# Cross-attention with a gate: the gate's value part summed in PSUM, probabilities divided before they are turned

## The chip, the cores and the metric

One core of a Trainium2 chip runs the whole program. The metric is the device time of one execution in microseconds (us), as the median of several runs; lower is better. TensorE is called PE below (PEld for its weight loads), VectorE DVE, ScalarE ACT, GpSimd POOL and SyncE SP.

## The reference

Sixteen batches, each with 512 query rows `q` and 77 context rows `k = v`, all of width 512. Everything is float32.

```
qp = q @ Wq + bq
kp = k @ Wk + bk
vp = v @ Wv + bv
w = softmax(qp @ kp.T / sqrt(512))
x = w @ vp
gate = concat(qp, x) @ Wg + bg
x = x * mask * sigmoid(gate)
return x + q
```

## The kernel before

**Two parts.** A preparation (to about 119 us) turns weights and context into three things: `mt`, per batch a matrix that takes rows of q straight to scores; the product Wq·Wg1 in `ws`, which takes rows of q straight to their part of the gate; and, per context row, the value (`v`) and the value times the lower half of Wg (`vg`), stored in `v_dram`. To keep float32 accuracy at the speed of the fp32r type, operands are split in a high and a low part (HI, LO), and a product is three matmuls, HI·HI, HI·LO and LO·HI (`PRODUCTS`).

**The loop** runs over NT = 64 tiles of 128 query rows, four for each batch. PE's program for step n is written out by hand: `main(n, (0, 1))`, `attend(n - 2)`, `main(n, (2,))`, `turn_probs(n - 1)`, `main(n, (3,))`. The engines take their instructions in the order of their own program and wait on semaphores (`wait_ge`).

- `main(n)` (L410, matmuls at L427) is 24 matmuls of 296 columns: 4 chunks of the width, 3 products, 2 halves h. Each half is one PSUM bank with 39 scores, one column left over, and 256 columns of the gate's x part. `main_ps` has two pairs of banks (4, 5 and 0, 1), used in turn.
- `softmax_max(n)` on DVE takes the scores out of PSUM (`sc`, L744) and finds their maximum (L747). `exps(n)` on ACT makes the probabilities, not yet divided, in `prob` (L579 with the row sums, then L581). `x_part(n)` on ACT (L570) copies the gate's x part from PSUM into `gx`; `main(n + 2)`, which reuses the banks, waits for that copy.
- `row_factors(n)` on DVE takes the reciprocal of the row sums (`rinv`, L753) and multiplies it by half the mask (`out_factor`, L757).
- `turn_probs(n)` on PE (L440) transposes `prob`, as soon as the exponentials are done. `high_probs(n)` on ACT (L590, L592) and `low_probs(n)` on DVE (L762) split the result into `wT`.
- `attend(n)` on PE is four matmuls of 512 columns: two for the gate's value part into `vgate_ps` (banks 2 and 3 in turn, L454 and L455), two for the attention itself into bank 6 (L460, L461). The first operand has 128 rows, the second 125 (`K_B`).
- `gate(n)` on DVE (L768): gx = vgate_ps · rinv + gx. `tanh_tile(n)` on ACT (L602): tanh(gx / 2), from which the sigmoid follows. `product(n)` on DVE (L776): (tanh + 1) · attn_ps. `output(n)` on DVE (L790): product · out_factor + the rows of x, which is then stored.

**Order on the other engines.** DVE in step n: `softmax_max(n-1)`, in step 1 alone the copy of the x weights into `ws[1]` (L803), `output(n-3)`, `gate(n-2)`, `row_factors(n-1)`, `product(n-2)`, `low_probs(n-1)`. ACT in step n: `x_part(n-1)`, `exps(n-1)`, one chunk of the next batch's split (`split_x`, L610), `tanh_tile(n-2)`, `high_probs(n-1)`; in the last full step `high_probs` comes before `tanh_tile` and `low_probs` before `product`.

Of the kernel before, what the change touches and what calls it, by code (L numbers as in the profile page):

```python
# [8 lines left out]
ACT = mybir.ActivationFunctionType  # L9
# [76 lines left out]
def build(nc, io):  # L86
    with ExitStack() as es:
# [11 lines left out]
        main_ps, vgate_ps, attn_ps, turn_ps = [psum[:, 4:6], psum[:, 0:2]], bank[2:4], bank[6], bank[7]  # L99
# [19 lines left out]
        gx = sb("gx", D0 + 7424, [P, 3, D])  # L119
# [35 lines left out]
        out_factor = sb("out_factor", H0 + 2896, [P, T])  # L155
# [29 lines left out]
        main_done, sc_made, gx_made = sem("main_done"), sem("sc_made"), sem("gx_made")  # L185
        negmax_made, exp_made, rinv_made, factor_made = sem("negmax_made"), sem("exp_made"), sem("rinv_made"), sem("factor_made")
        turned, prob_zeroed = sem("turned"), sem("prob_zeroed")
        wT_zeroed, wT_hi, wT_dup, wT_lo = sem("wT_zeroed"), sem("wT_hi"), sem("wT_dup"), sem("wT_lo")
        vgate_done, pre_made = sem("vgate_done"), sem("pre_made")
# [155 lines left out]
        def _(pe):  # L345
# [64 lines left out]
            def main(n, chunks):  # L410

                b, q = n // T, slice(n % T * P, (n % T + 1) * P)
                ps = main_ps[n % 2]
                if chunks[0] == 0:
                    pe.wait_ge(mt_placed, b + 1)
                    if n == 0:
                        pe.wait_ge(job_drained, max(last_in_bank(4), last_in_bank(5)))
                    elif n == 1:
                        pe.wait_ge(job_drained, max(last_in_bank(0), last_in_bank(1)))
                    else:  # L420
                        pe.wait_ge(gx_made, n - 1)
                for c in chunks:
                    if n % T == 0:
                        pe.wait_ge(xT_lo, b * C + c + 1)
                    for s, m in PRODUCTS:
                        for h in range(2):
                            last = pe.matmul(ps[:, h, 0:HN], xT[b % 2][:, s, c, q], ws[b % 2][:, m, c, h, :],  # L427
                                             start=(c == 0 and (s, m) == PRODUCTS[0]), stop=(c == C - 1 and (s, m) == PRODUCTS[2]))
                if chunks[-1] == C - 1:
                    last.then_inc(main_done, 1)  # L430

            def turn_probs(n):
                pe.wait_ge(exp_made, 2 * (n + 1))
# [8 lines left out]
            def attend(n):  # L442
# [6 lines left out]
                if n >= 2:  # L449
                    pe.wait_ge(pre_made, n - 1)  # L450
                else:
                    pe.wait_ge(job_drained, last_in_bank(2 + n))
                ps = vgate_ps[n % 2]
                pe.matmul(ps[:, :], wT[:, 0, q], v[:, 0, D:2 * D], start=True, stop=False)  # L454
                pe.matmul(ps[:, :], wT[0:K_B, 1, q], v[0:K_B, 1, D:2 * D], start=False, stop=True).then_inc(vgate_done, 1)  # L455
# [34 lines left out]
        def _(act):  # L490
# [74 lines left out]
            def x_part(n):  # L565
                act.wait_ge(main_done, n + 1)
                act.wait_ge(sc_made, n + 1)
                if n >= 3:
                    act.wait_ge(tanh_made, n - 2)
                act.activation(gx[:, n % 3, :].rearrange("p (h n) -> p h n", h=2), main_ps[n % 2][:, :, HK + 1:HN], ACT.Copy).then_inc(gx_made, 1)  # L570

            def exps(n):
# [4 lines left out]
                if n >= T:  # L577
                    act.wait_ge(rinv_made, n - T + 1)
                act.activation(prob[:, i, 0:S], sc[:, i, 0:S], ACT.Exp, bias=neg, scale=-1.0,  # L579
# [14 lines left out]
            def tanh_tile(n):  # L594
                act.wait_ge(pre_made, n + 1)
# [6 lines left out]
                act.activation(tanh_sb[:, n % 2, :], gx[:, n % 3, :], ACT.Tanh, scale=0.5).then_inc(tanh_made, 1)  # L602
# [9 lines left out]
            for n in range(1, NT + 2):  # L612
                if n < NT:
                    x_part(n - 1)
                    exps(n - 1)
                elif n == NT:
                    exps(n - 1)
                    x_part(n - 1)
# [12 lines left out]
        def _(dve):  # L631
# [104 lines left out]
            def softmax_max(n):  # L736
# [7 lines left out]
                dve.scalar_tensor_tensor(sc[:, i, :].rearrange("p (h k) -> p h k", h=2), main_ps[i][:, :, 0:HK], -SCALE,  # L744
# [4 lines left out]
            def row_factors(n):  # L749
# [5 lines left out]
                if n == 0:  # L755
                    dve.wait_ge(half_made, 1)
                dve.tensor_scalar(out_factor[:, t], rinv[:, t], half_mask[:, n:n + 1], None, ALU.mult).then_inc(factor_made, 1)  # L757
# [5 lines left out]

            def gate(n):
                dve.wait_ge(vgate_done, n + 1)
                dve.wait_ge(gx_made, n + 1)
                dve.wait_ge(rinv_made, n + 1)
                dve.scalar_tensor_tensor(gx[:, n % 3, :], vgate_ps[n % 2][:, :], rinv[:, n % T:n % T + 1], gx[:, n % 3, :],  # L768
                                         ALU.mult, ALU.add).then_inc(pre_made, 1)
# [9 lines left out]
            def output(n):  # L779
# [9 lines left out]
                dve.wait_ge(factor_made, n + 1)  # L789
                dve.scalar_tensor_tensor(out_sb[:, t, :], prod_sb[:, n % 2, :], out_factor[:, t:t + 1],  # L790
# [6 lines left out]
            for n in range(1, NT + 3):  # L797
# [6 lines left out]
                if n == NT + 1:  # L804
                    gate(n - 2)
                if n >= 3:
                    output(n - 3)
                if 2 <= n <= NT:
                    gate(n - 2)
                if n <= NT:  # L810
                    row_factors(n - 1)
# [98 lines left out]
```

## Time and profile before

| | us |
|---|---|
| median of 3 runs (403.69 to 404.24) | 404.05 |
| the profiled execution | 403.37 |
| its span, first to last instruction | 401.6 |
| PE busy in the span | 392.1 |
| DVE busy | 268.6 |
| ACT busy | 230.2 |
| POOL busy | 134.0 |

The profile is of one execution, whose own time differs a little from the median; durations below are from it. A busy share is a mean over the whole span, and matmuls are pipelined: the duration of one is longer than its distance to the next. What a matmul costs in a row of matmuls is read from the chain of waits, or as the length of a stretch divided by the number in it.

### The profile page before, as it was taken

How to read it: one execution, taken by the hardware profiler on the slowest of the kernel's cores; microseconds unless marked ns; L12 is line 12 of the kernel's file. 1: busy time of each engine (PE TensorE's matmuls, PEld its weight loads, DVE VectorE, ACT ScalarE, POOL GpSimd, SP SyncE). 2: the span in 40 equal slices, each digit the busy share in tenths (PEclk: the TensorE clock that was granted, in tenths of full speed). 3: DMA queues.
4: the chain of work that ended last, by engine and by line, in shares of the span. 5: the costliest groups of instructions: out<-in, count | busy, mean ns of one | idle time of the engine just before them, and what ended most of it. 6: DMA issues, size and time to landing. Idle time of an engine off the chain costs nothing.

```text
span 401.6 us, 7363 instructions
## 1 busy us (share of the span) xinstructions
PE 392.1 (98%) x2386; PEld 359.9 (90%) x2386; DVE 268.6 (67%) x647; ACT 230.2 (57%) x587; POOL 134.0 (33%) x115
## 2 busy tenths in 40 slices
PE   7999999999999999999999999999999999999994
PEld 4889986888879999999999999999999999999992
DVE  4687548665337777777677677677677677677676
ACT  5654233323427667666666666666666666766653
POOL 0004116543939432423333332333333243242100
PEclk9999999999999999999999999999999999999997
DMA  7994633558989997888978888797888879688122
GB/s 255 397 416 178 153 87 127 197 173 279 276 298 286 341 273 199 265 213 277 235 219 268 219 258 224 250 248 208 261 220 280 188 270 265 186 267 257 72 79 78
DMA packets 43440, 92.78 MB, mean 231 GB/s; under 512 B 5099, under 2 KB 5099, under 8 KB 42763
## 3 DMA queue, kind: packets, MB, share of 16 engines
q1 hardware_dynamic: 42539, 90.75, 73.9%
q10 hardware_dynamic: 864, 1.57, 1.1%
q8 instruction: 19, 0.31, 0.3%
q14 instruction: 18, 0.15, 0.1%
HBM read 65.03 MB, written 27.27 MB: 230 GB/s over the span
## 4 chain that ended last, share of the span: by engine, by line
PE 93%; ACT 2%; DVE 2%; DMA 1%; POOL 1%; issue 1%; DVEq 0%; ACTq 0%
PE psum L427 52%; PE psum L349 22%; PE psum L455 4%; PE psum L461 4%; PE psum L454 4%; PE psum L460 4%; PE psum L372 3%; PE psum L440 2%; DMA wkT_raw<-in_wkT 1%; POOL wg L822 1%; PE psum L407 1%; ACT tanh_sb L602 0%; ACT vT L496 0%; DVE gx L768 0%; DVE vg_f L727 0%
## 5 line engine op out<-in xcount | busy, mean ns | idle before, releaser
L427 PE MATMUL psum<-ws,xT 128*128 128x296 f32 x1536 | 227.5, 303 | 0.0
L427 PEld LDWEIGHTS psum<-ws,xT 128*128 128x128 f32 x1536 | 218.7, 189 | 5.5
L822 POOL TENSOR_TENSOR xT<-x_raw,xT 128x512 fp32r<-128x512 f32 x64 | 82.5, 1291 | 147.9 <-ACT xT L610 147.9
L768 DVE SCALAR_TENSOR_TENSOR gx<-psum,rinv,gx 128x512 f32<-128x512 f32 x64 | 48.1, 751 | 50.4 <-PE psum L455 50.4
L602 ACT ACTIVATE tanh_sb<-gx 128x512 f32<-128x512 f32 x64 | 40.5, 633 | 54.0 <-DVE gx L768 53.9
L776 DVE SCALAR_TENSOR_TENSOR prod_sb<-tanh_sb,psum 128x512 f32<-128x512 f32 x64 | 44.0, 688 | 24.1 <-ACT tanh_sb L602 24.1
L570 ACT ACTIVATE gx<-psum 128x512 f32<-128x512 f32 x64 | 38.4, 599 | 37.6 <-DVE sc L744 37.6
L790 DVE SCALAR_TENSOR_TENSOR out_sb<-prod_sb,out_factor,x_rows 128x512 f32<-128x512 f32 x64 | 48.9, 765 | 0.4 <-issue 0.3
L610 ACT ACTIVATE xT<-x_raw 128x512 fp32r<-128x512 f32 x60 | 37.1, 620 | 0.1
L349 PE MATMUL psum<-wg,vT 128*128 128x512 f32 x120 | 29.8, 394 | 1.2 <-DVE vT L638 1.1
L349 PE MATMUL psum<-wv,ctxT 128*128 128x512 f32 x120 | 30.0, 398 | 0.0
L349 PEld LDWEIGHTS psum<-wg,vT 128*128 128x128 f32 x120 | 22.2, 188 | 7.2 <-DVE vT L638 1.7
L349 PE MATMUL psum<-ctxT,g_s 128*128 128x390 f32 (+1 forms) x144 | 27.9, 354 | 0.0
L349 PEld LDWEIGHTS psum<-ctxT,g_s 128*128 128x128 f32 x144 | 26.3, 188 | 1.3
L454 PE MATMUL psum<-v_ext,wT 128*128 128x512 f32 x64 | 25.3, 395 | 1.1 <-ACT wT L592 0.9
L460 PE MATMUL psum<-v_ext,wT 128*128 128x512 f32 x64 | 25.6, 399 | 0.5 <-DVE prod_sb L776 0.5
L461 PE MATMUL psum<-v_ext,wT 125*128 125x512 f32 x64 | 25.8, 402 | 0.0
L349 PEld LDWEIGHTS psum<-wv,ctxT 128*128 128x128 f32 x120 | 21.9, 188 | 4.3
L455 PE MATMUL psum<-v_ext,wT 125*128 125x512 f32 x64 | 25.2, 394 | 0.0
L822 POOL TENSOR_TENSOR v_st<-v_f,v_st 128x512 fp32r<-128x512 f32 x10 | 13.1, 1315 | 30.3 <-ACT v_st L492 30.3
L579 ACT ACTIVATE prob<-sc,negmax 128x77 f32<-128x77 f32 x64 | 22.5, 352 | 0.8 <-DVE negmax L747 0.8
L592 ACT ACTIVATE wT<-wT 32x128 fp32r<-32x128 f32 x64 | 19.7, 308 | 2.0
(77 smaller groups left out, 422.2 us busy)
## 6 DMA issues: line engine op xcount, KB each, us to landing
x_rows<-in_x SPq DMA_DIRECT2D x32, 512.0 KB, 6.3
out_y<-out_sb SPq DMA_DIRECT2D x64, 256.0 KB, 2.3
x_raw<-in_xT SPq DMA_DIRECT2D x62, 256.0 KB, 5.2
v_dram<-v_st SPq DMA_DIRECT2D x20, 512.0 KB, 3.6
v_ext<-v_dram SPq DMA_DIRECT2D x32, 320.0 KB, 5.8
v_ext<-v_dram SPq DMA_DIRECT2D x16, 192.0 KB, 6.7
ctxT_raw<-in_ctxT SPq DMA_DIRECT2D x4, 640.0 KB, 10.2
ctx_rows<-in_ctx SPq DMA_DIRECT2D x4, 640.0 KB, 5.7
```

The source lines that it names most:

```text
L349: last = pe.matmul(ps, lhs(s, c), rhs(m, c), start=(c == 0 and n == 0), stop=(c == C - 1 and n == 2))
L427: last = pe.matmul(ps[:, h, 0:HN], xT[b % 2][:, s, c, q], ws[b % 2][:, m, c, h, :], start=(c == 0 and (s, m) == PRODUCTS[0]), stop=(c == C ...
L454: pe.matmul(ps[:, :], wT[:, 0, q], v[:, 0, D:2 * D], start=True, stop=False)
L455: pe.matmul(ps[:, :], wT[0:K_B, 1, q], v[0:K_B, 1, D:2 * D], start=False, stop=True).then_inc(vgate_done, 1)
L460: pe.matmul(attn_ps[:, :], wT[:, 0, q], v[:, 0, 0:D], start=True, stop=False)
L461: pe.matmul(attn_ps[:, :], wT[0:K_B, 1, q], v[0:K_B, 1, 0:D], start=False, stop=True).then_inc(attn_done, 1)
L570: act.activation(gx[:, n % 3, :].rearrange("p (h n) -> p h n", h=2), main_ps[n % 2][:, :, HK + 1:HN], ACT.Copy).then_inc(gx_made, 1)
L602: act.activation(tanh_sb[:, n % 2, :], gx[:, n % 3, :], ACT.Tanh, scale=0.5).then_inc(tanh_made, 1)
L768: dve.scalar_tensor_tensor(gx[:, n % 3, :], vgate_ps[n % 2][:, :], rinv[:, n % T:n % T + 1], gx[:, n % 3, :], ALU.mult, ALU.add).then_inc( ...
L776: dve.scalar_tensor_tensor(prod_sb[:, n % 2, :], tanh_sb[:, n % 2, :], 1.0, attn_ps[:, :], ALU.add, ALU.mult).then_inc(prod_made, 1)
L790: dve.scalar_tensor_tensor(out_sb[:, t, :], prod_sb[:, n % 2, :], out_factor[:, t:t + 1], x_rows[b % 2][:, t, :], ALU.mult, ALU.add).then_ ...
L822: pool.tensor_tensor(dst, src, f32(hi_), ALU.subtract).then_inc(made, 1)
```

## The change

In words: the probabilities are multiplied by the reciprocal of their row sum on DVE (`normalise`, in the place of `row_factors`), before the turn, which now waits for that (`prob_made`). So `attend` yields values that need no further division, and the value part of the gate can be added by PE right onto the x part, which still stands in `main`'s two banks: its two matmuls of 512 columns become four of 256, two for each bank, with `start=False`. The tanh reads the sum from PSUM. `x_part`, `gate`, `gx`, `vgate_ps` and `out_factor` go; `output` multiplies by half the mask alone. `main_ps` gets a third pair of banks (2, 3), and `main(n)` waits for the tanh of tile n-3.

```diff
-        main_ps, vgate_ps, attn_ps, turn_ps = [psum[:, 4:6], psum[:, 0:2]], bank[2:4], bank[6], bank[7]
+        main_ps, attn_ps, turn_ps = [psum[:, 4:6], psum[:, 0:2], psum[:, 2:4]], bank[6], bank[7]
...
             def main(n, chunks):
-                ps = main_ps[n % 2]
+                ps = main_ps[n % 3]
...
+                    elif n == 2:
+                        pe.wait_ge(job_drained, max(last_in_bank(2), last_in_bank(3)))
                     else:
-                        pe.wait_ge(gx_made, n - 1)
+                        pe.wait_ge(tanh_made, n - 2)
...
             def turn_probs(n):
-                pe.wait_ge(exp_made, 2 * (n + 1))
+                pe.wait_ge(prob_made, n + 1)
...
-                if n >= 2:
-                    pe.wait_ge(pre_made, n - 1)
-                else:
-                    pe.wait_ge(job_drained, last_in_bank(2 + n))
-                ps = vgate_ps[n % 2]
-                pe.matmul(ps[:, :], wT[:, 0, q], v[:, 0, D:2 * D], start=True, stop=False)
-                pe.matmul(ps[:, :], wT[0:K_B, 1, q], v[0:K_B, 1, D:2 * D], start=False, stop=True).then_inc(vgate_done, 1)
+                ps = main_ps[n % 3]
+                for i, rows in enumerate((P, K_B)):
+                    for h in range(2):
+                        last = pe.matmul(ps[:, h, HK + 1:HN], wT[0:rows, i, q], v[0:rows, i, D + h * (D // 2):D + (h + 1) * (D // 2)],
+                                         start=False, stop=(i == 1), skip_group_check=True)
+                last.then_inc(pre_done, 1)
...
-            def x_part(n):
-                act.wait_ge(main_done, n + 1)
-                act.wait_ge(sc_made, n + 1)
-                if n >= 3:
-                    act.wait_ge(tanh_made, n - 2)
-                act.activation(gx[:, n % 3, :].rearrange("p (h n) -> p h n", h=2), main_ps[n % 2][:, :, HK + 1:HN], ACT.Copy).then_inc(gx_made, 1)
...
             def exps(n):
...
+                if n >= 2:
+                    act.wait_ge(prob_made, n - 1)
...
             def tanh_tile(n):
-                act.wait_ge(pre_made, n + 1)
+                act.wait_ge(pre_done, n + 1)
...
-                act.activation(tanh_sb[:, n % 2, :], gx[:, n % 3, :], ACT.Tanh, scale=0.5).then_inc(tanh_made, 1)
+                act.activation(tanh_sb[:, n % 2, :].rearrange("p (h n) -> p h n", h=2), main_ps[n % 3][:, :, HK + 1:HN],
+                               ACT.Tanh, scale=0.5).then_inc(tanh_made, 1)
...
             for n in range(1, NT + 2):
-                if n < NT:
-                    x_part(n - 1)
+                if n <= NT:
                     exps(n - 1)
-                elif n == NT:
-                    exps(n - 1)
-                    x_part(n - 1)
...
-            def row_factors(n):
+            def normalise(n):
                 t = slice(n % T, n % T + 1)
                 dve.wait_ge(exp_made, 2 * (n + 1))
                 dve.reciprocal(rinv[:, t], rowsum[:, t]).then_inc(rinv_made, 1)
                 dve.wait_ge(rinv_made, n + 1)
                 if n == 0:
-                    dve.wait_ge(half_made, 1)
-                dve.tensor_scalar(out_factor[:, t], rinv[:, t], half_mask[:, n:n + 1], None, ALU.mult).then_inc(factor_made, 1)
+                    dve.wait_ge(prob_zeroed, 1)
+                dve.tensor_scalar(prob[:, n % 2, :], prob[:, n % 2, :], rinv[:, t], None, ALU.mult).then_inc(prob_made, 1)
...
-            def gate(n):
-                dve.wait_ge(vgate_done, n + 1)
-                dve.wait_ge(gx_made, n + 1)
-                dve.wait_ge(rinv_made, n + 1)
-                dve.scalar_tensor_tensor(gx[:, n % 3, :], vgate_ps[n % 2][:, :], rinv[:, n % T:n % T + 1], gx[:, n % 3, :],
-                                         ALU.mult, ALU.add).then_inc(pre_made, 1)
...
-                dve.scalar_tensor_tensor(out_sb[:, t, :], prod_sb[:, n % 2, :], out_factor[:, t:t + 1],
+                dve.scalar_tensor_tensor(out_sb[:, t, :], prod_sb[:, n % 2, :], half_mask[:, n:n + 1],
                                          x_rows[b % 2][:, t, :], ALU.mult, ALU.add).then_inc(out_made, 1)
...
-                if n == NT + 1:
-                    gate(n - 2)
...
-                if 2 <= n <= NT:
-                    gate(n - 2)
                 if n <= NT:
-                    row_factors(n - 1)
+                    normalise(n - 1)
```

## Rows read from the trace of the kernel before

**Rows 1.** The page: its first line and part 1 (busy, share of span, instructions).

```profile
span 401.6 us, 7363 instructions
...
PE 392.1 (98%) x2386; PEld 359.9 (90%) x2386; DVE 268.6 (67%) x647; ACT 230.2 (57%) x587; POOL 134.0 (33%) x115
```

**Rows 2.** Stretch by windows: length, then busy us of each engine, granted clock.

```profile
200.00:386.00 186.00, 186.00 (x1248) 178.49 (x1247) 131.38 (x345) 122.37 (x341) 59.95 (x51) 1.00 0.77 228
```

**Rows 3.** Chain that ended last, 120 to 140: start us, length, what.

```profile
119.89 3.41 PE psum L427 x25
...
127.62 0.11 PE psum L440
127.73 2.47 PE psum L427 x18
130.20 0.23 PE psum L454
...
130.90 0.24 PE psum L461
131.14 0.82 PE psum L427 x6
```

**Rows 4.** The same chain over the whole span, longest pieces.

```profile
72.20 5.51 PE psum L349 x24
...
387.35 2.46 PE psum L427 x18
```

**Rows 5.** Groups by line and form: total busy us, mean ns, idle before.

```profile
L790 DVE SCALAR_TENSOR_TENSOR out_sb<-prod_sb,out_factor,x_rows 128x512 f32<-128x512 f32 x64 | 48.9, 765 | 0.4 <-issue 0.3
L768 DVE SCALAR_TENSOR_TENSOR gx<-psum,rinv,gx 128x512 f32<-128x512 f32 x64 | 48.1, 751 | 50.4 <-PE psum L455 50.4
...
L570 ACT ACTIVATE gx<-psum 128x512 f32<-128x512 f32 x64 | 38.4, 599 | 37.6 <-DVE sc L744 37.6
...
L461 PE MATMUL psum<-v_ext,wT 125*128 125x512 f32 x64 | 25.8, 402 | 0.0
...
L762 DVE TENSOR_TENSOR wT<-psum,wT 77x128 fp32r<-77x128 f32 x64 | 18.0, 281 | 0.3 <-ACT wT L590 0.3
...
L757 DVE TENSOR_SCALAR out_factor<-rinv,half_mask 128x1 f32<-128x1 f32 x64 | 13.7, 214 | 2.3
```

**Rows 6.** Timeline of one tile's turn, from 203: start us, length, engine, line.

```profile
203.39 0.32 ACT L581 ACTIVATE prob<-sc,negmax 128x48 f32<-128x48 f32 x1
...
205.05 0.63 ACT L602 ACTIVATE tanh_sb<-gx 128x512 f32<-128x512 f32 x1 [0.81 <-DVE gx L768]
...
205.22 0.14 PEld L440 LDWEIGHTS psum<-ident,prob 128*128 128x128 f32 x1
```

**Rows 7.** Timeline, first tile of the loop, from 121.

```profile
121.42 1.72 DVE L803 CAST ws<-ws 128x2048 fp32r<-128x2048 f32 x1
...
123.06 0.15 DVE L753 RECIPROCAL rinv<-rowsum 128x1 f32<-128x1 f32 x1
123.14 0.27 PE L440 MATMUL psum<-ident,prob 128*128 128x128 f32 x1
...
123.25 0.21 DVE L757 TENSOR_SCALAR out_factor<-rinv,half_mask 128x1 f32<-128x1 f32 x1
```

**Rows 8.** Timeline, the last tiles, from 393.

```profile
393.49 0.32 ACT L581 ACTIVATE prob<-sc,negmax 128x48 f32<-128x48 f32 x1
...
393.87 0.33 PE L440 MATMUL psum<-ident,prob 128*128 128x128 f32 x1
...
395.53 0.69 DVE L776 SCALAR_TENSOR_TENSOR prod_sb<-tanh_sb,psum 128x512 f32<-128x512 f32 x1 [0.56 <-ACT tanh_sb L602]
...
396.75 0.63 PE L461 MATMUL psum<-v_ext,wT 125*128 125x512 f32 x1
...
397.58 0.69 DVE L776 SCALAR_TENSOR_TENSOR prod_sb<-tanh_sb,psum 128x512 f32<-128x512 f32 x1
```

More of the change, by code:

```diff
@@ L118, in build @@
         prob = sb("prob", D0 + 7168, [P, 2, P])
-        gx = sb("gx", D0 + 7424, [P, 3, D])
         sc = sb("sc", D0 + 8960, [P, 2, SK])
@@ L154, in build @@
         bqbk = sb("bqbk", H0 + 2888, [P, 1])
-        out_factor = sb("out_factor", H0 + 2896, [P, T])
         negmax = sb("negmax", H0 + 2920, [P, T])
@@ L184, in build @@
         sb_filled, sb_out, sb_in = sem("sb_filled"), sem("sb_out"), sem("sb_in")
-        main_done, sc_made, gx_made = sem("main_done"), sem("sc_made"), sem("gx_made")
-        negmax_made, exp_made, rinv_made, factor_made = sem("negmax_made"), sem("exp_made"), sem("rinv_made"), sem("factor_made")
+        main_done, sc_made = sem("main_done"), sem("sc_made")
+        negmax_made, exp_made, rinv_made, prob_made = sem("negmax_made"), sem("exp_made"), sem("rinv_made"), sem("prob_made")
         turned, prob_zeroed = sem("turned"), sem("prob_zeroed")
         wT_zeroed, wT_hi, wT_dup, wT_lo = sem("wT_zeroed"), sem("wT_hi"), sem("wT_dup"), sem("wT_lo")
-        vgate_done, pre_made = sem("vgate_done"), sem("pre_made")
+        pre_done = sem("pre_done")
         attn_done = sem("attn_done")
@@ L427, in main @@
                             last = pe.matmul(ps[:, h, 0:HN], xT[b % 2][:, s, c, q], ws[b % 2][:, m, c, h, :],
-                                             start=(c == 0 and (s, m) == PRODUCTS[0]), stop=(c == C - 1 and (s, m) == PRODUCTS[2]))
+                                             start=(c == 0 and (s, m) == PRODUCTS[0]), stop=(c == C - 1 and (s, m) == PRODUCTS[2]), skip_group_check=True)
                 if chunks[-1] == C - 1:
@@ L743, in softmax_max @@
                     dve.wait_ge(exp_made, 2 * (n - 1))
-                dve.scalar_tensor_tensor(sc[:, i, :].rearrange("p (h k) -> p h k", h=2), main_ps[i][:, :, 0:HK], -SCALE,
+                dve.scalar_tensor_tensor(sc[:, i, :].rearrange("p (h k) -> p h k", h=2), main_ps[n % 3][:, :, 0:HK], -SCALE,
                                          sb_row[:, :, :, b], ALU.mult, ALU.add).then_inc(sc_made, 1)
@@ L788, in output @@
                     dve.wait_ge(vg_stored[1], 16 * (KT // 2))
-                dve.wait_ge(factor_made, n + 1)
-                dve.scalar_tensor_tensor(out_sb[:, t, :], prod_sb[:, n % 2, :], out_factor[:, t:t + 1],
+                if n == 0:
+                    dve.wait_ge(half_made, 1)
+                dve.scalar_tensor_tensor(out_sb[:, t, :], prod_sb[:, n % 2, :], half_mask[:, n:n + 1],
                                          x_rows[b % 2][:, t, :], ALU.mult, ALU.add).then_inc(out_made, 1)
```

## Prediction

> **What bounds the kernel now.** I read the page first. TensorE (PE) is busy for 98% of a span of 401.6 us [rows 1]. That figure is a mean over stages and matmul ends are modelled, so I went on to the table by windows: between 200 and 386 us PE is busy for 186.00 of 186.00 us at a granted clock of 1.00, while VectorE (DVE) has 131 and ScalarE (ACT) 122 [rows 2]. The chain of waits says the same in another way: in the loop it consists of PE instructions only, one behind the other, with no other engine and no "issue" between them [rows 3]. So in the loop over 64 tiles a DVE or ACT instruction that is taken away gives nothing, and a PE instruction that is added costs its whole distance to the next one.
>
> I therefore take PE's cadence apart. Eighteen main matmuls (296 columns) take 2.47 and 2.46 us [rows 3, 4], or 136.9 ns each. The turn of the probabilities (L440) takes 0.11 us [rows 3]. The stretch that starts at 127.73 and the one that starts at 387.35 are the same place, 60 tiles apart [rows 3, 4], so a tile takes 259.62/60 = 4.327 us. Subtract 24 x 136.9 = 3.286 and 0.11, and the four 512-column matmuls of attend have 0.931 us, 232.7 ns each. The four pieces from 130.20 to 131.14 agree (0.94) [rows 3].
>
> **The change part by part.**
>
> *Work taken off DVE and ACT.* The gate sum (L768, 751 ns), the copy of the x part (L570, 599 ns) and the multiplication for out_factor (L757, 214 ns) go [rows 5]: 0.97 us a tile off DVE (the product below takes some 0.3 of it back) and 0.60 off ACT. In the loop they lie beside a full PE, so I cost this gain at nothing. Tanh stays, reads PSUM in place of SBUF, and should take about what the x-part copy from PSUM took, 599 ns.
>
> *Value part of the gate on PE, 62 tiles on the path.* Two 512-column matmuls (2 x 232.7 = 465.5 ns) become four of 256 columns, each with a weight load of its own, as L427's pairs with the same weights have now (as many loads as matmuls, 2386 and 2386 [rows 1]). No 256-column matmul stands in the trace. From above, it costs no more than the 296-column one, 136.9 ns: 4 x 136.9 - 465.5 = +82 ns, x 62 = +5.1 us. From below, a matmul with loaded weights follows a 128-column one after 0.11 us [rows 3]: 4 x 110 - 465.5 = -25 ns, x 62 = -1.6 us. The straight line through 296 and 512 columns falls by 95.8 ns over 216 columns, 0.4435 ns per column, and gives 136.9 - 40 x 0.4435 = 119.2 ns for 256. I take it, since 256 lies only 40 columns from a measured row: 4 x 119.2 - 465.5 = +11.3 ns, x 62 = **+0.7 us**.
>
> The Trainium skill speaks against this step. Its page "TensorE: Matmul & The Clock Gate", section "Back-to-back issue gap", has for a stream of load and matmul about 81 ns per matmul at 128 columns and 131 at 512, so a narrower matmul is hardly cheaper. An estimate with that slope (0.13 ns per column) from 136.9 puts 256 columns at 131.7 ns, and the step at 62 x 61 ns = +3.8 us instead of +0.7. The trace has 232.7 ns at 512 and 110 at 128, so the page's figures don't hold here, though its idea may; it is close to the first rival below.
>
> *Dividing ahead of the turn, in the loop.* The turn (L440) now waits on a product by the reciprocal over prob's 128x128, in place of the exponentials alone. That product isn't in the trace. Its lower bound is the 128x1 form of the same instruction, 214 ns; its upper bound adds 127 columns at the slope from there to L790 (765 ns at 512 columns, 1.08 ns a column): 351 ns [rows 5]. I take 281 ns, the 77x128 operation of L762 [rows 5]. Chain: the second exponential ends at 203.71; 0.05 to start the reciprocal, 0.15 for it, 0.04 to the next (123.21 to 123.25 [rows 7]), 0.28: 204.23. PE begins the turn's weight load at 205.22 [rows 6]. Cover: 1.0 us, and nothing is paid. DVE is free for it, as the gate sum no longer stands ahead of the reciprocal in its queue. Were the cover gone, each tile would pay the excess.
>
> *Other waits.* main(n) now waits for tanh of n-3 in place of an x part. Tanh runs from 205.05 to 205.68 [rows 6] and will start earlier by most of the 751 ns of the gate sum. The next main starts some 0.14 + 0.11 + 0.82 us after 205.22, at 206.29 [rows 3, 6]. Covered by 0.6 us even if tanh doesn't move. attend loses its wait on the gate sum.
>
> *First tile.* Here the cover is missing. DVE's queue has the copy into ws[1] (L803) between the first maximum and the first reciprocal: it runs from 121.42 to 123.14, so the reciprocal comes at 123.06 to 123.21 [rows 7], though the exponentials were done before. Today PE doesn't care, and its turn runs at 123.14 and ends at 123.41. After the change the product runs from 123.25 to 123.53. From probabilities ready to the end of the turn PE needs 394.20 - 393.81 = 0.39 us [rows 8], so it ends at 123.92. Everything behind it on PE (main of tile 1, then all tiles) waits: **+0.51 us**, once (0.44 to 0.58 with 214 and 351 ns). PE never idles afterwards, so nothing absorbs it.
>
> *Last tiles.* After the last main matmul the chain is no longer PE's. The last exponential ends at 393.81 and the turn ends at 394.20 [rows 8]. With reciprocal and product between (0.05 + 0.15 + 0.04 + 0.28) the turn ends 0.52 later. ACT takes high_probs of the last tile ahead of tanh of the last but one, so that tanh, its product (395.53), and the last attention matmuls, which wait for that product and end at 397.38 [rows 8], move by 0.52 too, less 0.03 for the shorter tanh: 397.87. The last product started at 397.58 because tanh ended just before; now that tanh is long done and the product starts on the matmuls, at about 397.93 with the usual 0.05. The gate sum that goes gives nothing, as another chain is late next: **+0.35 us**. The bounds are -0.1 and +0.45; the lower one is for last matmuls that take the loop's 0.40 us each in place of 0.63 [rows 5, 8].
>
> **Sum.** 0.70 + 0.51 + 0.35 = +1.56 us. The profiled execution took 403.37 us (span 401.6 and 1.8 around it), which gives 404.9. It lies 0.7 us under the median of the runs, 404.05; on that the sum gives **405.6 us**. Own range of this case: 404.8 to 406.6.
>
> **Rivals.**
>
> *A floor under the 256-column matmul.* If the weight load, and not the columns, sets the distance, four matmuls cost up to 4 x 136.9 ns: +5.1 + 0.9 = +6.0, up to 410.0 us, with 407 to 408 for a floor near 125 to 128 ns. For it: fp32r weights are loaded for every matmul, and no row is shorter than 136.9 with main's operands. Against it: the 0.11 us from the turn to the next main matmul, whose weights are of the same kind [rows 3].
>
> *PE streams faster when the other readers fall away (not slower).* The place is each matmul of the loop. In the preparation a 512-column matmul takes 5.51/24 = 229.6 ns [rows 4], 3.1 less than in the loop; a main matmul ahead of the loop's full traffic takes 3.41/25 = 136.4, 0.5 less [rows 3]. If the reads of gx, of two PSUM banks and the writes of gx are the reason, each tile gains 24 x 0.5 + 2 x 3.1 + 4 x 1.5 = 24 ns, x 62 = -1.5 us, and the time is 404.1, no change. It decides as soon as the gain is over some 12 ns a tile, as then under 0.8 us remain of the sum. Against it: DVE and ACT are a third idle in any case, and the difference in rows is as small as their rounding.
>
> *A new wait stalls every tile.* If the product or the tanh came over 0.6 to 1.0 us later than reckoned, each 0.1 us beyond would add 6.2 us: 412 and more. The covers above speak against it.
>
> *The change doesn't do what it says:* excluded for the instruction counts; four matmuls for two must appear.
>
> **How the numbers follow.** Forecast 0.62; floor (406.6 to 410) 0.18; faster streams 0.14, of which 0.03 faster than before; stall 0.03; the first-tile stall hidden together with a shorter end, "faster" or "same", 0.03. A measurement can tell about 0.2%, 0.8 us, from no change. Slower by more: 0.80; within: 0.16; faster: 0.04. For eight in ten, the range takes the forecast, the nearer part of the floor and the upper part of faster streams: 404.5 to 408.0.
>
> **What would show it.** Tile period 4.338 us in the chain of waits and main matmuls still 136.9 ns (a floor shows as 4.36 to 4.41, faster streams as 4.32). PE idle of about 0.5 us ahead of the turn at 123 us, released by DVE's product on prob, and none ahead of later turns. In the last tiles the turn ends 0.5 us later behind the last exponential, and the last product is released by PE rather than by tanh. I am wrong if the trace shows the first turn on time, if the period falls, or if main waits on tanh.

## The result, and the profile after

The changed kernel takes 406.66 us (median of 6 runs) beside 403.92 us for the kernel before, measured with it: the ratio is 1.0075, with a 95% interval of 1.0059 to 1.0091. It is slower, by 2.7 us in the medians and 3.0 by the ratio. The forecast was slower by 1.56 us, 405.6 us, in a range of 404.5 to 408.0. The sign, the range and the three places where the time goes were right; the sizes were not, and all three terms were off by about half or more. That the total still lies within the range is in part luck: two terms were too small and one too large, and 406.66 us is just outside the 404.8 to 406.6 that the prediction gave its own case and at the edge of the 406.6 to 410 that it gave its first rival, a floor under the narrow matmul, which e7 refutes below.

The page's first line and part 1, and the table by windows for the middle of the loop, which answer to [rows 1, 2]:

```profile
span 404.4 us, 7347 instructions
...
PE 393.9 (97%) x2514; PEld 366.9 (91%) x2514; DVE 240.9 (60%) x583; ACT 198.4 (49%) x523; POOL 134.4 (33%) x115
```

```profile
200.00:386.00 186.00, 186.00 (x1326) 182.03 (x1326) 111.77 (x299) 101.10 (x298) 60.23 (x51) 1.00 0.78 230
```

DVE and ACT are lighter (240.9 and 198.4 us busy, where they had 268.6 and 230.2), and PE is as full as it was: 186.00 of 186.00 us. So nothing that came off the two engines shows in the loop. PE has 128 more matmuls, two for each tile.

The chain of waits around the first tiles (start, length, what), which answers to [rows 3]:

```profile
123.70 0.55 DVE prob L748
...
124.30 0.33 PE psum L440
124.62 2.46 PE psum L427 x18
127.08 0.48 PE psum L452 x4
127.57 0.24 PE psum L459
127.81 0.24 PE psum L460
...
128.97 2.47 PE psum L427 x18
```

Two things are to be seen. The first turn (L440) is preceded by DVE's product on prob, so it is a wait of PE; no later turn has one, but for the last, behind the loop's main matmuls. And in a tile the four narrow matmuls take 0.48 us where two wide ones took 0.46 to 0.47, while the two wide ones behind them take 0.24 each in place of 0.23. The place 59 tiles on, from the same view of the whole span:

```profile
385.81 2.47 PE psum L427 x18
```

(385.81 - 128.97)/59 = 4.353 us for a tile, where it was 4.327.

The groups by line (total busy us, mean ns, idle before), which answer to [rows 5]:

```profile
L596 ACT ACTIVATE tanh_sb<-psum 128x512 f32<-128x512 f32 x64 | 38.3, 598 | 23.0 <-PE psum L452 23.0
...
L748 DVE TENSOR_SCALAR prob<-prob,rinv 128x128 f32<-128x128 f32 x64 | 19.5, 305 | 2.2
```

Tanh from PSUM takes 598 ns, the product 286 ns in the median of its 64 executions (305 in the mean). Both are as forecast. The timeline at the first tiles (answers to [rows 7]) shows why the mean is higher:

```profile
121.22 1.29 POOL L803 TENSOR_TENSOR v_st<-vg_f,v_st 128x512 fp32r<-128x512 f32 x1 [4.58 <-ACT v_st L491]
...
121.86 1.73 DVE L788 CAST ws<-ws 128x2048 fp32r<-128x2048 f32 x1
...
122.45 1.71 POOL L848 MEMSET ws<- 128x640 f32 x1
...
123.51 0.15 DVE L744 RECIPROCAL rinv<-rowsum 128x1 f32<-128x1 f32 x1
123.70 0.54 DVE L748 TENSOR_SCALAR prob<-prob,rinv 128x128 f32<-128x128 f32 x1
...
126.80 1.30 POOL L803 TENSOR_TENSOR xT<-x_raw,xT 128x512 fp32r<-128x512 f32 x1
...
126.98 1.20 DVE L748 TENSOR_SCALAR prob<-prob,rinv 128x128 f32<-128x128 f32 x1
```

The first product takes 0.54 us and the second 1.20, each beside a GpSimd (POOL) instruction. GpSimd's clearing of ws[1] is itself drawn out: it takes 1.71 us beside DVE's copy, and 0.64 in e12, without it.

The timeline at the end (answers to [rows 8]):

```profile
395.38 0.29 DVE L735 SCALAR_TENSOR_TENSOR sc<-psum,sb_row 128x78 f32<-128x78 f32 x1 [0.22 <-PE psum L427]
...
397.22 0.33 PE L440 MATMUL psum<-ident,prob 128*128 128x128 f32 x1 [0.72 <-DVE prob L748]
...
398.86 0.69 DVE L760 SCALAR_TENSOR_TENSOR prod_sb<-tanh_sb,psum 128x512 f32<-128x512 f32 x1 [0.68 <-ACT tanh_sb L596]
...
399.94 0.40 PE L460 MATMUL psum<-v_ext,wT 125*128 125x512 f32 x1
400.43 0.69 DVE L760 SCALAR_TENSOR_TENSOR prod_sb<-tanh_sb,psum 128x512 f32<-128x512 f32 x1
401.16 0.75 DVE L775 SCALAR_TENSOR_TENSOR out_sb<-prod_sb,half_mask,x_rows 128x512 f32<-128x512 f32 x1
```

For all kernels below I cut the trace into three stretches: from the first of the 30 main matmuls in a row (119.04 us in the kernel before) to the end of the first turn; from there to the last scores (L744 before, L735 after); and from there to the end of the last output. The first main matmul itself came anywhere from 119.0 to 119.6 us.

| kernel | us to the end of the first turn | to the last scores | to the end | tile period |
|---|---|---|---|---|
| before, first trace | 4.37 | 269.15 | 6.49 | 4.327 |
| before, second trace (e0) | 4.37 | 269.55 | 6.49 | 4.333 |
| changed | 5.13 | 270.76 | 6.53 | 4.353 |
| e1, split only | 4.37 | 270.80 | 6.48 | 4.353 |
| e2, copy behind | 4.38 | 271.12 | 6.96 | 4.353 |
| e3, order at the end | 5.14 | 270.76 | 5.80 | 4.353 |
| e4, division only | 5.14 | 269.51 | 6.96 | 4.333 |
| e8, last two tiles | 4.37 | 269.15 | 5.78 | 4.327 |
| e9, narrow last | 4.38 | 270.06 | 8.79 | 4.334 |
| e11, other product | 4.94 | 270.32 | 7.08 | 4.346 |
| e12, copy on GpSimd | 4.38 | 270.72 | 6.51 | 4.353 |

The change costs 0.76 us at the first turn, 1.2 to 1.6 us over the loop (against the second and the first trace of the kernel before), and 0.04 us at the end: 2.0 to 2.4 of the 2.7 to 3.0 us. The rest is not placed. The changed kernel's trace has 0.45 us more than the first trace of before even ahead of the loop, but the second trace of before has 0.34 of this too.

The column of the end also depends on the granted clock of PE. Behind the last main matmuls PE works only part of the time (0.90 of the 2.00 us from 394 to 396 in the first trace of before), and somewhere near the end the clock falls from 2.4 to 1.2 GHz. Here are the windows from the start to the end of the last two attention matmuls, for the two traces of before, the changed kernel and e2 (length, busy us of PE, PEld, DVE, ACT and POOL, then the clock, where 1.00 is 2.4 GHz and 0.50 is 1.2):

```profile
396.28:397.38 1.10, 1.10 (x2) 0.38 (x2) 1.10 (x2) 0.46 (x1) 0.00 (x0) 0.57 0.00 0
...
397.03:397.77 0.74, 0.74 (x2) 0.29 (x2) 0.74 (x2) 0.10 (x1) 0.00 (x0) 1.00 0.00 0
...
399.60:400.34 0.74, 0.74 (x2) 0.30 (x2) 0.73 (x1) 0.07 (x1) 0.00 (x0) 0.98 0.00 0
...
399.20:400.37 1.17, 1.17 (x2) 0.45 (x2) 0.73 (x1) 0.09 (x1) 0.00 (x0) 0.54 0.00 0
```

The pair takes 0.74 us where the clock lasts and 1.10 to 1.17 where it falls meanwhile (1.22 in e11, wholly at 0.50). The kernel before shows both, in two executions of the same program. Its end is 6.49 us either way, as its last gate sum and tanh end later; the end of the changed kernel goes by this pair, and e2, with the same program there, needs 6.96.

### The profile page after: what moved, and what is told of

The parts are those of the page before. It is cut to its first block, busy times and chain, and to the rows that moved or that the text cites. A ratio compares the mean times of both kernels' runs of the same rounds, so it can differ in the third digit from the quotient of the medians.

```text
span 404.4 us, 7347 instructions
## 1 busy us (share of the span) xinstructions
PE 393.9 (97%) x2514; PEld 366.9 (91%) x2514; DVE 240.9 (60%) x583; ACT 198.4 (49%) x523; POOL 134.4 (33%) x115
## 4 chain that ended last, share of the span: by engine, by line
PE 93%; DVE 2%; ACT 2%; DMA 1%; issue 1%; POOL 1%; DVEq 0%; ACTq 0%
PE psum L427 51%; PE psum L347 21%; PE psum L452 7%; PE psum L459 4%; PE psum L460 4%; PE psum L370 3%; PE psum L440 2%; DMA wkT_raw<-in_wkT 1%; POOL wg L803 1%; PE psum L405 1%; ACT vT L495 0%; DVE vT L629 0%; DVE vg_f L718 0%; DVE prod_sb L760 0%; ACT wg L491 0%
## 5 line engine op out<-in xcount | busy, mean ns | idle before, releaser
L596 ACT ACTIVATE tanh_sb<-psum 128x512 f32<-128x512 f32 x64 | 38.3, 598 | 23.0 <-PE psum L452 23.0
L775 DVE SCALAR_TENSOR_TENSOR out_sb<-prod_sb,half_mask,x_rows 128x512 f32<-128x512 f32 x64 | 48.5, 757 | 0.3 <-issue 0.3
L584 ACT ACTIVATE wT<-psum 128x128 fp32r<-128x128 f32 x64 | 17.8, 278 | 51.6 <-PE psum L440 51.6
L452 PE MATMUL psum<-v_ext,wT 128*128 128x256 f32 (+1 forms) x256 | 41.5, 283 | 0.8 <-ACT wT L586 0.8
L452 PEld LDWEIGHTS psum<-v_ext,wT 128*128 128x128 f32 (+1 forms) x256 | 36.0, 189 | 1.1 <-ACT wT L586 1.1
L753 DVE TENSOR_TENSOR wT<-psum,wT 77x128 fp32r<-77x128 f32 x64 | 18.4, 287 | 25.6 <-ACT wT L584 25.4
L735 DVE SCALAR_TENSOR_TENSOR sc<-psum,sb_row 128x78 f32<-128x78 f32 x64 | 18.3, 285 | 14.8 <-PE psum L427 14.6
L459 PE MATMUL psum<-v_ext,wT 128*128 128x512 f32 x64 | 25.7, 402 | 0.6 <-DVE prod_sb L760 0.6
L460 PE MATMUL psum<-v_ext,wT 125*128 125x512 f32 x64 | 25.5, 399 | 0.0
```

The lines of the kernel that those rows point to most:

```text
L452: last = pe.matmul(ps[:, h, HK + 1:HN], wT[0:rows, i, q], v[0:rows, i, D + h * (D // 2):D + (h + 1) * (D // 2)], start=False, stop=(i == 1 ...
L459: pe.matmul(attn_ps[:, :], wT[:, 0, q], v[:, 0, 0:D], start=True, stop=False)
L460: pe.matmul(attn_ps[:, :], wT[0:K_B, 1, q], v[0:K_B, 1, 0:D], start=False, stop=True).then_inc(attn_done, 1)
L596: act.activation(tanh_sb[:, n % 2, :].rearrange("p (h n) -> p h n", h=2), main_ps[n % 3][:, :, HK + 1:HN], ACT.Tanh, scale=0.5).then_inc(t ...
L753: dve.tensor_tensor(wT[0:S, 1, q], turn_ps[0:S, q], f32(wT[0:S, 0, q]), ALU.subtract).then_inc(wT_lo, 1)
```

## The experiments

**e1: the split alone.** In the kernel before:

```diff
-                pe.matmul(ps[:, :], wT[:, 0, q], v[:, 0, D:2 * D], start=True, stop=False)
-                pe.matmul(ps[:, :], wT[0:K_B, 1, q], v[0:K_B, 1, D:2 * D], start=False, stop=True).then_inc(vgate_done, 1)
+                for i, rows in enumerate((P, K_B)):
+                    for h in range(2):
+                        last = pe.matmul(ps[:, h * (D // 2):(h + 1) * (D // 2)], wT[0:rows, i, q], v[0:rows, i, D + h * (D // 2):D + (h + 1) * (D // 2)],
+                                         start=(i == 0 and h == 0), stop=(i == 1), skip_group_check=True)
+                last.then_inc(vgate_done, 1)
```

> The kernel before, with only the gate's value part changed: four matmuls of 256 columns in place of two of 512, into the same bank as before; the gate sum on DVE and everything else stay. Theory (the narrow matmuls themselves cost it): the tile period rises from 4.327 to about 4.353 us, as in the changed kernel, and the time by 62 x 0.026 = 1.6 us, to some 405.5. Rival (it is the place: adding into main's banks, the third pair, tanh reading there): the period is 4.338 by the line of the prediction, and the time rises by 0.7 us at most.

405.34 us beside 403.65, ratio 1.0042 (1.0029 to 1.0055). The chain of one tile of e1 is that of the changed kernel:

```profile
130.28 0.48 PE psum L456 x4
130.76 0.24 PE psum L463
131.00 0.24 PE psum L464
```

The period is 4.353. So the loop's term comes with the split alone, and neither the place in main's banks, nor the third pair, nor tanh from PSUM has a part in it: the theory held against this rival.

**e4: the division alone.** The kernel before with `normalise` in place of `row_factors`, ahead of the gate sum in DVE's order; the gate sum multiplies by 1.0.

```diff
-                pe.wait_ge(exp_made, 2 * (n + 1))
+                pe.wait_ge(prob_made, n + 1)
...
-                dve.scalar_tensor_tensor(gx[:, n % 3, :], vgate_ps[n % 2][:, :], rinv[:, n % T:n % T + 1], gx[:, n % 3, :],
+                dve.scalar_tensor_tensor(gx[:, n % 3, :], vgate_ps[n % 2][:, :], 1.0, gx[:, n % 3, :],
```

> The kernel before, with only the division moved ahead of the turn (and ahead of the gate sum in DVE's order); the gate's value part stays two matmuls of 512 columns in banks of its own, copied x part and gate sum stay. Theory (the first tile and the narrow matmuls are separate terms): the tile period stays 4.327, the first turn comes 0.7 to 0.8 us later as in the changed kernel, and with 0 to 0.5 us at the end the time is 404.6 to 405.2. Rival (the wait on the product costs PE in every tile, here or in the changed kernel): the period rises by 0.01 us or more, and the time by over 1.4 us.

405.64 us beside 403.65, ratio 1.0056 (1.0041 to 1.007): more than expected. The first turn is 0.77 us late and the end 0.47 us longer, within the 0 to 0.5 that were expected. These are 1.2 us; the rest of the 2.0 is not placed. Its period of 4.333 looked like a cost in every tile, until e0.

**e0: the kernel before, traced again.**

> The kernel before once more, unchanged, for a second trace of it. Theory: its tile period is a property of the kernel and comes out at 4.327 us again, so the 4.333 of the division alone (e4) is that kernel's own 0.4 us; the first main matmul starts anywhere from 119.0 to 119.6 us, so that the half microsecond by which the preparation differed between the traces is no effect of the change. Rival: the period is 4.333 here too and e4's excess is variation between executions, or the preparation ends at 119.0 to 119.1 again and the later ends belong to the kernels that divide ahead.

One run, 404.13 us, period 4.333, and the loop begins 0.34 us later than in the first trace (while e7, which divides ahead, begins at 119.10). The rival held on the period: a trace of the same kernel can differ by 0.006 us a tile, 0.4 us in the whole loop. So 0.3 to 0.4 us are within what executions differ by, ahead of the loop and in it, and a single trace can't tell such a sum.

Where the 0.006 us lie can be read from the starts of PE's instructions, as means over the even part of the loop. The turn and the 18 main matmuls behind it take 2.572 us in the first trace and 2.578 in the second; the four matmuls of attend take 0.934 us in both, and the six main ones behind them 0.821. e4 has 2.578 and 0.934, so the division costs nothing in the loop. The changed kernel and e1 have 2.578 too, with 0.957 for their six matmuls of attend. Their like is therefore the second trace, and like with like the split costs 4.353 - 4.333 = 0.020 us a tile, 1.2 us over the loop.

**e2: DVE's copy moved behind the first product.**

```diff
-                if n == 1:
-                    dve.wait_ge(job_done, NJ)
-                    dve.tensor_copy(ws[1][:, HI, :, :, HK + 1:HN], ws[0][:, HI, :, :, HK + 1:HN]).then_inc(ws_copied, 1)
...
                 if n <= NT:
                     normalise(n - 1)
+                if n == 1:
+                    dve.wait_ge(job_done, NJ)
+                    dve.tensor_copy(ws[1][:, HI, :, :, HK + 1:HN], ws[0][:, HI, :, :, HK + 1:HN]).then_inc(ws_copied, 1)
```

> The changed kernel, with DVE's copy into ws[1] moved from ahead of the first product (normalise of tile 0) to behind it. Theory (the first turn waits for that copy): PE's idle time ahead of the first turn, 0.76 us in the trace, falls under 0.2, the tile period stays 4.353, and the time falls by 0.6 to 0.76 us, to about 406.0. Rival (the copy only moves the delay, to low_probs of tile 0 or to the second maximum, or the first product is held up by GpSimd in any case): the wait of PE comes back at the first attend or the second turn, and the time stays within 0.2 us of 406.66.

406.42 us beside 403.65, ratio 1.0065 (1.0053 to 1.0077). Both sides had a part of it. The first turn is on time (4.38 us), but the wait comes back, as the timeline shows:

```profile
122.89 0.29 DVE L748 TENSOR_SCALAR prob<-prob,rinv 128x128 f32<-128x128 f32 x1
123.02 1.91 POOL L849 CAST ws<-ws 128x2048 fp32r<-128x2048 f32 x1
123.09 2.92 DVE L792 CAST ws<-ws 128x2048 fp32r<-128x2048 f32 x1
...
125.94 0.27 DVE L753 TENSOR_TENSOR wT<-psum,wT 77x128 fp32r<-77x128 f32 x1
...
126.28 0.54 PEld L452 LDWEIGHTS psum<-v_ext,wT 128*128 128x128 f32 x4 [0.21 <-issue]
```

The copy now takes 2.92 us, as GpSimd's own copy (1.91 us) started first: DVE's ends 1.08 us after it. In the changed kernel too it ended 1.08 us after a GpSimd instruction that had started first, the subtraction at 121.22. low_probs of tile 0 (L753) stands behind it and the first attend waits for that. The loop's stretch is 0.36 us longer for it (271.12 against 270.76), so half of the 0.75 us saved at the first turn came back. The other half does not show in the profiled execution, as its end fell in the lower clock and took 0.43 us more.

**e12: the copy given to GpSimd.**

```diff
-                if n == 1:
-                    dve.wait_ge(job_done, NJ)
-                    dve.tensor_copy(ws[1][:, HI, :, :, HK + 1:HN], ws[0][:, HI, :, :, HK + 1:HN]).then_inc(ws_copied, 1)
...
-            pool.tensor_copy(ws[1][:, LO, :, :, HK + 1:HN], ws[0][:, LO, :, :, HK + 1:HN]).then_inc(ws_copied, 1)
+            for part in (HI, LO):
+                pool.tensor_copy(ws[1][:, part, :, :, HK + 1:HN], ws[0][:, part, :, :, HK + 1:HN]).then_inc(ws_copied, 1)
```

> The changed kernel, with DVE's copy into ws[1] given to GpSimd, which makes it behind its own. Theory (the first turn is late because that copy stands ahead of the first product in DVE's queue): the first turn comes within 0.1 us of its place in the kernel before, counted from the first main matmuls (4.37 us from the first of the 30 in a row to the end of the turn, against 5.13), nothing comes back at the first attend, the period stays 4.353, and the time falls by 0.75 us to about 405.9. Rival (the delay comes back, in the split of x on GpSimd that now starts 2 us later, or in the first attend): PE waits elsewhere before tile 5, and the time stays within 0.3 us of 406.66.

405.72 us beside 403.97, ratio 1.0042 (1.0028 to 1.0056), where the changed kernel had 1.0075. The chain has no wait left at the first turn:

```profile
119.40 4.10 PE psum L427 x30
123.50 0.11 PE psum L440
123.61 2.46 PE psum L427 x18
```

From 119.40 to 123.61 it is PE alone, 4.21 us; in the changed kernel the same stretch took 0.75 us more. Nothing came back. This shows the second term: DVE's copy ahead of the first product. Without it the clearing takes 0.64 us and the product 0.29, so both parts of the 0.76 us, the late start and the long product, go with the copy.

**e11: the product in another form.** In the changed kernel:

```diff
-                dve.tensor_scalar(prob[:, n % 2, :], prob[:, n % 2, :], rinv[:, t], None, ALU.mult).then_inc(prob_made, 1)
+                dve.scalar_tensor_tensor(prob[:, n % 2, :], prob[:, n % 2, :], rinv[:, t], prob[:, n % 2, :], ALU.mult, ALU.min).then_inc(prob_made, 1)
```

> The changed kernel, with the product of prob and the reciprocal in a form with two inputs from SBUF (prob times the reciprocal, then the smaller of that and prob, the same values). Theory (the product's form takes a port that GpSimd holds for a whole instruction, so in the first tile it waits for GpSimd's clearing of ws[1]): the first product takes 0.30 to 0.37 us in place of 0.54, since that clearing only writes, and PE's wait ahead of the first turn is 0.2 us shorter; the product of tile 1, 1.20 us beside GpSimd's subtraction, which reads, is long again. Rival (DVE itself is slow there, just behind its long copy): 0.5 us or more again for the first, and the second tells nothing.

One run, 406.31 us. The timeline:

```profile
122.29 1.72 POOL L848 MEMSET ws<- 128x640 f32 x1
...
123.55 0.35 DVE L748 SCALAR_TENSOR_TENSOR prob<-prob,rinv 128x128 f32<-128x128 f32 x1
...
126.65 1.44 DVE L748 SCALAR_TENSOR_TENSOR prob<-prob,rinv 128x128 f32<-128x128 f32 x1
126.65 3.84 POOL L803 TENSOR_TENSOR xT<-x_raw,xT 128x512 fp32r<-128x512 f32 x3
```

The first product takes 0.35 us beside the clearing, where it took 0.54, and the first turn is 0.19 us sooner (4.94 against 5.13). Beside GpSimd's subtraction, which reads, it is held up as before (1.44 us); in the median the product takes 0.35 us in this form, so the clearing no longer delays it at all. The theory held, in one trace. The Trainium skill states this rule on its page "SBUF — State Buffer", section "Who interferes with whom": a DVE instruction in a two-port mode, which `tensor_scalar` may enter, and a GpSimd instruction exclude each other for a whole instruction, and one with two SBUF inputs is held up only by a GpSimd instruction that reads. The two pairs of durations, 0.54 and 1.20 us in the one form, 0.35 and 1.44 in the other, agree with it.

**e3: the order of the last full step.** In the changed kernel, tanh always ahead of high_probs and product always ahead of low_probs:

```diff
-                if n == NT:
-                    high_probs(n - 1)
                 if n >= 2:
                     tanh_tile(n - 2)
-                if n < NT:
+                if n <= NT:
                     high_probs(n - 1)
```

> The changed kernel, with the order of the last full step as in all others: tanh of tile 62 ahead of high_probs of tile 63 on ACT, product of tile 62 ahead of low_probs of tile 63 on DVE. Theory (at the end the last attention matmuls wait for the product of tile 62, which waits for its tanh behind high_probs): that product starts at once after tanh, the last attention matmuls follow the gate's without a gap, and the end comes 0.6 to 0.7 us sooner, about 406.0. Rival (high_probs and low_probs of tile 63 come later by as much as tanh and product take): no change within 0.2 us.

405.89 us beside 403.65, ratio 1.0057 (1.0043 to 1.0071). In the timeline tanh of tile 62 (396.65) and its product (397.26) no longer wait for the last turn:

```profile
395.48 0.29 DVE L733 SCALAR_TENSOR_TENSOR sc<-psum,sb_row 128x78 f32<-128x78 f32 x1 [0.22 <-PE psum L427]
...
396.65 0.57 ACT L596 ACTIVATE tanh_sb<-psum 128x512 f32<-128x512 f32 x1
...
397.26 0.69 DVE L758 SCALAR_TENSOR_TENSOR prod_sb<-tanh_sb,psum 128x512 f32<-128x512 f32 x1
...
399.81 0.69 DVE L758 SCALAR_TENSOR_TENSOR prod_sb<-tanh_sb,psum 128x512 f32<-128x512 f32 x1 [0.87 <-ACT tanh_sb L596]
400.53 0.75 DVE L773 SCALAR_TENSOR_TENSOR out_sb<-prod_sb,half_mask,x_rows 128x512 f32<-128x512 f32 x1
```

From the last scores to the end 5.80 us, where the changed kernel has 6.53: 0.73 us sooner, a little more than expected.

**e5: both pairs split.** e1, and the attention's two wide matmuls cut in the same way into four narrow ones.

> The kernel before, with both pairs of attend split: eight matmuls of 256 columns in place of four of 512. Theory (each narrow matmul costs some 6.6 ns more than half a wide one): twice the cost of e1, a tile period of 4.327 + 0.053 = 4.380 us and a time 3.3 us over that of the kernel before. Rival (the cost is one disturbance for each tile, where the width changes): the period stays at 4.353 and the time at 1.7 us over.

405.13 us beside 403.78, ratio 1.0032 (1.0022 to 1.0042), and no rise of the period over e1 (4.352):

```profile
130.41 0.48 PE psum L456 x4
130.89 0.48 PE psum L465 x4
```

Eight narrow matmuls take 0.96 us, 120 ns each. The theory that each narrow matmul costs 6.6 ns more than half a wide one falls.

**e7: half left out.** The changed kernel with `for h in range(1)` in the gate's value part.

> The changed kernel, with the second half of the gate's value part left out (two of the four narrow matmuls of each tile; the gate of those columns lacks it). The tile period falls by two narrow matmuls. By the prediction's line (119.2 ns) it comes to 4.115 us; if a narrow matmul costs what the rise of the period says, 123 ns, to 4.107; if a weight load set its distance at 136.9, to 4.080.

One run, without the value part in half of the gate's columns: 392.21 us, period 4.120, a little over the highest of the three expectations. Two narrow matmuls fewer give 4.353 - 4.120 = 0.233 us, as much as one wide one costs [rows 3]. What remains:

```profile
130.82 0.24 PE psum L452 x2
131.06 0.24 PE psum L459
131.30 0.24 PE psum L460
```

A weight load as the floor (the first rival, 136.9 ns) is out. At the margin a narrow matmul costs 117 ns, half of a wide one; yet the tile as a whole is 0.02 us longer than with wide ones. So that cost does not come with each narrow matmul; it is a matter of the sequence.

**e9 and e10: the order.** The matmuls of e1, with the wide ones first and the narrow ones last (e9; the waits that free `wT` and `v_ext` go by the gate's part then):

```diff
-                    act.wait_ge(attn_done, n - T + 1)
+                    act.wait_ge(vgate_done, n - T + 1)
```

> The kernel of e1 (before, with the gate's value part in four narrow matmuls), with attend turned round: the two wide matmuls of the attention first, the four narrow ones of the gate behind them. Until now: period 4.327 and 4.333 in two traces of the kernel before, 4.353 with four narrow and two wide, 4.352 with eight narrow, 4.120 with two narrow and two wide. Theory (a narrow matmul costs the 119 ns of the line, 11 ns a tile in all, and the wide ones that follow narrow ones lose the rest, 0.010 to 0.015 us a tile): with no wide one behind a narrow one the period comes to 4.338 to 4.344. Rival (the rest belongs to the mixture or to the number of matmuls and not to their order): 4.353 again.

```profile
130.42 0.23 PE psum L458
130.65 0.23 PE psum L459
130.89 0.48 PE psum L462 x4
```

The period falls to 4.334, that of the kernel before in its second trace and 0.006 us over the first: with the narrow ones last the split costs the loop nothing that these traces can tell. (The time is 406.76 beside 403.97, ratio 1.007, 1.0043 to 1.0096. The last scores come 0.5 us later, in the last full step alone, and the end is 2.3 us longer: the last gate's matmuls now stand behind the attention's, which wait for the product of tile 62, and PE ran there at a granted clock of 0.50.) That is below what the theory allowed. e10 takes two narrow ones and a wide one in turn:

> The kernel of e1, with narrow and wide matmuls in turn: two narrow ones and the wide one with the same weights, then again two narrow and one wide. Theory (a wide matmul behind narrow ones loses time): two such places in each tile in place of one, period 4.360 to 4.368. Rival (order doesn't matter): 4.353.

One run, 405.93 us, and a period of 4.340, between the two orders, where the theory of a loss at each wide matmul behind a narrow one wanted 4.360 or more. This theory falls as well. The order matters, by 0.02 us a tile between e1 and e9, one trace each; what in the order does it is open. The 0.006 us between e9 and e10 are no more than two traces of one kernel differ by. Nor does the 4.346 of e11 come from its other product: e11 has the 2.572 us of the first trace of before for the turn and the 18 main matmuls, and 0.956 for attend. Like with like, 4.346 - 4.327, the split costs 0.019 us there, as much as above.

**e8: a version from both.** The kernel before, with the new way for the last two tiles alone and e3's order; the core of it:

```diff
+LATE = NT - 2
...
+                if n >= LATE:
+                    pe.wait_ge(prob_made, n - LATE + 1)
+                else:
+                    pe.wait_ge(exp_made, 2 * (n + 1))
...
+                if LATE <= n - 1 < NT:
+                    row_factors(n - 1)
+                if 2 <= n < LATE + 2:
+                    gate(n - 2)
+                if n - 1 < LATE:
+                    row_factors(n - 1)
```

> The kernel before, with the new way (division ahead of the turn, the gate's value part added in main's banks, tanh from PSUM) for the last two tiles alone, and the order of e3 in the last full step. Theory (the change costs 0.026 us in each tile of the loop and 0.76 at the first turn, and gains at the end, where e3's stretch from the last scores to the end was 5.8 us against 6.5): period 4.327, the first turn on time, the end 0.6 to 0.7 us sooner, some 403.0. Rival (the gain of e3 at the end needs the three pairs of banks or the lighter queues of the loop): the time stays within 0.2 us of the kernel before.

403.29 us beside 403.78, ratio 0.9989 (0.9978 to 1.0). The end is 0.71 us shorter (392.53 to 398.31), with nothing paid in the loop or at the first turn:

```profile
392.53 0.27 DVE L760 SCALAR_TENSOR_TENSOR sc<-psum,sb_row 128x78 f32<-128x78 f32 x1
...
397.56 0.75 DVE L810 SCALAR_TENSOR_TENSOR out_sb<-prod_sb,half_mask,x_rows 128x512 f32<-128x512 f32 x1
```

The trace shows the whole gain; in the times 0.5 us of it is left, and the interval just reaches 1, so it is not told apart from the kernel before. No run has the order of e3 alone in the kernel before, so how much of the gain needs the new way is open.

## Why the prediction was right or wrong, step by step

- **What bounds the loop**: right. PE is full before and after, and 0.97 us a tile off DVE and 0.60 off ACT gave nothing.
- **The gate's value part, +0.70 us**: the sign is right, but the term was mis-sized; 1.2 us like with like, 1.6 against the first trace, whose faster period is a matter of the execution. Of the 20 ns a tile, where the prediction had 11, the narrow matmuls themselves make 18: by PE's starts they take 120.6 ns each, not the line's 119.2, and the two wide ones that they replace took 464 ns, not 465.5. The two wide ones behind them take 4 ns more, the six main ones behind those 2 less. The step that failed is the straight line, taken at its value: 1.4 ns on one matmul is half of a term of 11 ns. The sum also depends on the order (4.334 to 4.353 us for the same six matmuls), for which the prediction had no row.
- **The division in the loop, cover of 1.0 us**: right; no turn but the first waits, and the product takes 286 ns (281 taken).
- **Other waits**: right; neither main nor attend waits on tanh in the loop.
- **The first tile, +0.51 us**: place and mechanism right, size off: 0.76 (e12 gives 0.75 back). The term that was mis-sized is the product's 0.28 us, which was 0.54 there, held up by GpSimd's clearing (e11). The row of DVE's copy [rows 7] stood in the prediction; that GpSimd's clearing ran beside it was not looked at.
- **The last tiles, +0.35 us**: 0.04 in the trace, within the bounds of -0.1 to +0.45. The turn comes 0.53 us later behind the last scores, as reckoned, and so does the product of tile 62 (0.51). What differed is the last pair of attention matmuls, 0.74 us in place of 1.10: the case of the lower bound. The step that failed took the pair's 0.63 us a matmul [rows 8] for a property of the kernel, while it was that of a granted clock of 0.57 on average; the changed kernel's pair ran at 0.98, as the pair of the kernel before did in its second trace (1.00). In e2, where the clock fell in time, the stretch is 6.96, which is the value that was forecast plus 0.1. So this term goes from 0.04 to 0.47 us with the execution, and it is luck which of them a trace shows.
- **The rivals**: the floor under the narrow matmul falls (e7), and with it the estimate from the Trainium skill ("TensorE: Matmul & The Clock Gate", section "Back-to-back issue gap"): 131.7 ns by the estimate, 117 to 121 here. Faster streams fall too: the period rose. No new wait stalls the loop.

## What to carry to other kernels

Where one engine is full, price an edit by that engine's distance from tile to tile, and keep the bounds wide if the edit changes the sequence of widths: the same six matmuls differed by 0.02 us a tile by their order alone. Trace the kernel before twice ahead of reading small differences, compare like parts of a tile, and look at the granted clock before a duration from the end of a kernel is carried over. A wait that is covered in every turn of a loop is to be looked at in its first turn by itself, with the work of the preparation that still stands in the queue, and with what the other engine of a shared port does in that moment. What is worth nothing in a full loop may still shorten the end, where no engine is full, if it is used there alone (0.71 us in the one trace of e8, not told apart in its times).

## What the hardware showed that was not expected

- A 128x128 product on DVE took 0.29 us alone, 0.54 beside a GpSimd clearing and 1.20 beside a GpSimd subtraction; DVE's copy of 2048 columns took 1.73 us where 0.65 us of a GpSimd subtraction were still to run, and 2.92 where 1.84 us of a GpSimd copy were: it ended 1.08 us after either.
- Four narrow and two wide matmuls cost 0.02 us a tile less with the wide ones first than with the narrow ones first. The cause is open.
- Two traces of the same kernel differed by 0.006 us in every tile, all of it in the turn and the 18 main matmuls behind it, and by 0.34 us ahead of the loop. The same two values for this part of a tile, 2.572 and 2.578 us, come back in e11 and in the changed kernel. Why there are two is open.
- The last two attention matmuls took 0.74 us at a granted clock of 0.98 to 1.00 and 1.22 at 0.50, and two executions of one kernel differed in this.
